# Making the low halves of three node blocks behind the attention instead of within it

## The diff under test

VectorE no longer makes the low halves of blocks 0, 1 and 2 inside the unit loop. Those of blocks 0 and 1 come directly behind its last max/min, that of block 2 behind the three steps that take the last block's results, and ahead of the last block's norm. TensorE, which before waited for all three ahead of the second layer, now waits for one low half ahead of tile 0, for the second ahead of tile 8 (`LT` is 8) and for the third ahead of tile 16.

```diff
--- before.py
+++ after.py
@@ -56,7 +56,7 @@
     NORM, POWER = 5, 3
     POWER_AT = 15
 
-    SUMS_AT, BACK_AT, TAKE_AT, STATS_AT, NORMALISE_AT, LOW_AT = 2, (2, 4, 7), (5, 7, 10), 13, 18, 24
+    SUMS_AT, BACK_AT, TAKE_AT, STATS_AT, NORMALISE_AT = 2, (2, 4, 7), (5, 7, 10), 13, 18
     EAT_AT, SCALE_AT = 3, (4, 8)
 
     CASTS = 1, 1, 2, 2, 2, 2, 2, 4, 4, 4, 4, 4
@@ -541,12 +541,16 @@
 
             pe.wait_ge(l1_loaded[0], 16)
             pe.wait_ge(raw_made, HEADS * UNITS)
-            pe.wait_ge(parts1_ready, BLOCKS - 1)
+            pe.wait_ge(parts1_ready, 1)
             pe.wait_ge(back_taken, BACKS * (BLOCKS - 1))
             for k in range(BACKS):
+                if 4 * k == LT:
+                    pe.wait_ge(parts1_ready, 2)
                 members(0, 4 * k, 4 * k + 4)
                 back(BLOCKS - 1, k, (BACK, 4, 5)[k])
-            members(0, 4 * BACKS, LATER).then_inc(l1_begun, 1)
+            members(0, 4 * BACKS, 2 * LT)
+            pe.wait_ge(parts1_ready, BLOCKS - 1)
+            members(0, 2 * LT, LATER).then_inc(l1_begun, 1)
             pe.wait_ge(l1_loaded[1], 16)
             pe.wait_ge(back_taken, BACKS * BLOCKS)
             pe.sem_inc(passed, 1)
@@ -983,11 +987,13 @@
                     k = n - STOPS[g] - STATS_AT
                     if 0 <= k < NORM:
                         att_norm(g, k)
-                    if n == STOPS[g] + LOW_AT:
-                        finish_low(g)
-
+
+
+            finish_low(0)
+            finish_low(1)
             for k in range(BACKS):
                 finish(BLOCKS - 1, k, (BACK, 4, 5)[k])
+            finish_low(2)
             for k in range(NORM):
                 att_norm(BLOCKS - 1, k)
             finish_low(BLOCKS - 1)
```

## The program it belongs to

```python
def _L0_gnn_ref(x, adj, kernels, att_kernels):      # H = 2 heads, F = 64
    conv = jnp.einsum('nd,hdf->hnf', x, kernels)
    a_self = jnp.einsum('hnf,hf->hn', conv, att_kernels[:, :F])
    a_neigh = jnp.einsum('hnf,hf->hn', conv, att_kernels[:, F:])
    scores = jax.nn.elu(a_self[:, :, None] + a_neigh[:, None, :], alpha=1.0)
    mask = jnp.exp(adj * NEG_BIG) * NEG_BIG
    p = jax.nn.softmax(scores + mask[None, :, :], axis=-1)
    out = jnp.einsum('hnm,hmf->hnf', p, conv)
    return out.transpose(1, 0, 2).reshape(N, H * F)

def _L1_gnn_ref(X, H):
    msg = jnp.matmul(H.T, X)
    inv_deg = 1.0 / H.sum(axis=0)
    inv_deg = jnp.where(jnp.isinf(inv_deg), 0.0, inv_deg)
    return msg * inv_deg[:, None]

x = _layernorm(x + _L0_gnn_ref(x, adj, ...), axis=-1)
x = _layernorm(x + _L1_gnn_ref(x, adj), axis=-1)
x = _layernorm(x + _L2_gnn_ref(x, adj, L2_gnn_weight), axis=-1)
x = _layernorm(x + _L3_gnn_ref(x, adj, ...), axis=-1)
```

## Baseline

| what | us |
|---|---|
| median of 3 runs (881.65 to 881.77) | 881.77 |
| the profiled execution: its own time | 882.42 |
| the profiled execution: its span | 880.6 |
| busy in the span: TensorE 90% | 790.8 |
| VectorE 61% | 533.2 |
| ScalarE 52% | 462.2 |
| GpSimd 52% | 459.2 |

### Its profile

One profiled execution on the slowest core, in us unless ns is written; L12 is line 12 of the kernel. 1 busy time (PEld: TensorE's weight loads), 2 busy tenths in 40 slices (PEclk: granted clock), 3 DMA queues, 4 the chain that ended last, 5 costly groups with the idle time before them and its releaser, 6 DMA issues.

```text
span 880.6 us, 12205 instructions
## 1 busy us (share of the span) xinstructions
PE 790.8 (90%) x4542; PEld 342.8 (39%) x4542; DVE 533.2 (61%) x913; ACT 462.2 (52%) x661; POOL 459.2 (52%) x332
## 2 busy tenths in 40 slices
PE   6589898988789888998889999999999999999982
PEld 6111222212112121221113888885555554444442
DVE  4799999999999999999995252423112120000017
ACT  2778888779687796877964222121131222221244
POOL 1799999999899998998986011100001000000002
PEclk9799999999999998999999999999999999999996
DMA  9748989998879691540000265649567475574402
GB/s 163 85 63 136 102 98 112 122 149 132 88 153 95 102 115 24 130 110 1 1 0 13 74 182 130 177 110 191 96 139 149 95 161 125 100 172 111 95 0 96
DMA packets 249987, 92.40 MB, mean 105 GB/s; under 512 B 199312, under 2 KB 244048, under 8 KB 249936
## 3 DMA queue, kind: packets, MB, share of 16 engines
q1 hardware_dynamic: 236848, 74.75, 37.7%
q0 software_dynamic: 12672, 16.78, 20.8%
q10 hardware_dynamic: 416, 0.20, 0.1%
HBM read 89.59 MB, written 18.91 MB: 123 GB/s over the span
## 4 chain that ended last, share of the span: by engine, by line
PE 50%; DVE 25%; ACT 9%; issue 8%; POOL 5%; DMA 2%; POOLq 0%; SPq 0%; DVEq 0%; ACTq 0%
PE ps L576 25%; DVE xring L909 16%; PE ps L523 13%; ACT ps L673 7%; DVE ps L902 6%; PE ps L483 4%; POOL xring L389 4%; PE ps L491 2%; DMA xn<-in_x 2%; ACT xn L697 1%; PE ps L611 1%; PE ps L612 1%; PE ps L597 1%; PE ps L598 1%; PE ps L586 1%
## 5 line engine op out<-in xcount | busy, mean ns | idle before, releaser
L389 POOL TENSOR_TENSOR xring<-xring,mring 128x512 f32<-128x512 f32 (+1 forms) x256 | 400.5, 1598 | 20.4 <-DVE xring L909 19.5
L673 ACT ACTIVATE ps<-ea_row,e_bias,sc 128x512 f32<-128x512 f32 (+1 forms) x398 | 339.4, 892 | 87.2 <-DVE xring L909 87.0
L909 DVE SCALAR_TENSOR_TENSOR xring<-ea_row,floor_r,ps 128x1024 f32<-128x1024 f32 x256 | 317.7, 1278 | 6.1 <-DVE ps L902 0.5
L483 PE MATMUL ps<-xring,convx 128*64 128x512 f32 x1024 | 259.2, 628 | 60.5 <-POOL xring L389 54.2
L483 PEld LDWEIGHTS ps<-xring,convx 128*64 128x64 f32 x1024 | 64.1, 139 | 244.4 <-POOL xring L389 137.4
L376 POOL TENSOR_TENSOR rstd<-var,minus_half 128x4 f32<-128x4 f32 (+1 forms) x20 | 22.7, 1136 | 228.0 <-DVE var L931 228.0
L491 PE MATMUL ps<-xring,eb 128*32 128x512 f32 x1024 | 139.9, 619 | 0.0
L523 PE MATMUL ps<-parts_a,stream 128*128 128x257 f16 x1024 | 114.1, 274 | 0.0
L576 PE MATMUL ps<-stream,ea_row 128*128 128x512 fp8e4 x512 | 113.0, 379 | 0.0
L576 PE MATMUL ps<-stream,parts_a 128*128 128x512 fp8e4 x512 | 113.0, 379 | 0.0
L523 PEld LDWEIGHTS ps<-parts_a,stream 128*128 128x128 fp8e4 x1024 | 99.9, 98 | 14.2 <-issue 0.8
(11 more groups left out here) (111 smaller groups left out, 376.0 us busy)
## 6 DMA issues: line engine op xcount, KB each, us to landing
stream<-adj SPq DMA_DIRECT2D x7, 2048.0 KB, 10.2
adj<-in_adj POOLq DMA_DIRECT2D x10, 1024.0 KB, 17.4
adj<-in_adj POOLq DMA_DIRECT2D x10, 512.0 KB, 12.3
ea_row<-a_rows SPq DMA_DIRECT2D x6, 512.0 KB, 5.2
xn<-in_x SPq DMA_DIRECT2D x4, 512.0 KB, 9.1
out<-xn SPq DMA_DIRECT2D x8, 256.0 KB, 2.1
stream<-adj SPq DMA_DIRECT2D x1, 1536.0 KB, 7.7
adj<-in_adj POOLq DMA_DIRECT2D x4, 256.0 KB, 15.2
```

The source lines that it names most:

```text
L389: nc.gpsimd.tensor_tensor(rest, rest, mask_of(n, cols), ALU.mult).then_inc(p_made, 1)
L483: last = nc.tensor.matmul(ps[c * F:(c + 1) * F, 4 + h, :], convx[:, u, h, :], xring[:, n % XB, r * GW:(r + 1) * GW], start=u == 0, stop=u ...
L673: nc.scalar.activation(e_half(h)[:, c0:c1], ea_row[:, b % 2, h, c0:c1], ACT.Exp, bias=e_bias[:, h, u:u + 1], scale=sc[:, h, u:u + 1]).then ...
L909: nc.vector.scalar_tensor_tensor(out=xring[:, n % XB, h * BW:(h + 1) * BW], in0=ea_row[:, b % 2, h, :], scalar=floor_r[:, h, u:u + 1], in1 ...
```

## Forecast, written ahead of the run

The prediction took the attention's close chain of VectorE, GpSimd and TensorE as the bound, GpSimd having almost no slack. Its terms, -11.5 us there and +1.1 us of TensorE's wait, gave -10.4 us: 871.4 us, range 867.5 to 875.

## Measured

The edit saved 1.3% of the run time.

| | before | after |
|---|---|---|
| median, us | 881.71 (881.50 to 881.77) | 869.92 (869.34 to 871.71) |
| ratio to before, with its 95% interval | | 0.9868 (0.9856 to 0.9880) |
| span of the profiled execution, us | 880.6 | 868.2 |

The change made the kernel faster by 11.8 us, 1.3%. The prediction was 871.4 us. The two profiled executions lie 12.4 us apart, as that of the kernel before took 882.42 us, 0.7 more than its median.

What follows compares the result with a forecast made beforehand.

Steps and rivals of the forecast that it cites:

- That the low half waits for GpSimd: Attention: block 2's low half ended 1.09 us after GpSimd ran out of work, as if it could only run then.
- What the stops are worth: Attention: removing three stops of GpSimd behind the low halves was to gain 11.5 us together.
- two counts: Attention, three stops: 9.5 us counted by GpSimd's idle time, 13.4 us counted by VectorE's delay.
- the 2 us: Attention: VectorE's extra lead fills 2 us of GpSimd's other 10.0 us idle time, capped by ring and block turn.
- That the first two low halves cost nothing behind the attention: Behind the attention: ready at about 476.9 and 478.1, before TensorE's last product ends at 478.73; nothing lost.
- That TensorE waits for the third: Second layer: block 2's low half ends at 488.15, TensorE reaches its first tile at 487.1 and waits 1.1 us.
- The last block's low half: Behind the attention: slides from 497.8 to 499.0, costing nothing, as TensorE has tiles to do until 501.4.
- The other side, 884 us: TensorE or mask loads pace the attention, VectorE's lead is worthless, low halves delay TensorE: about 884 us; slower 0.03.

## Afterwards

### Why the prediction was right

Main cause of the outcome: inside the attention, where VectorE is the busiest engine (107.8 of 110 us in block 2 of the kernel before) and GpSimd waits for it, each of three low halves (what the fp16 rounding of a block's values left; the value and its high half are both in SBUF, so two inputs in SBUF) held VectorE until GpSimd had worked off the mask products that stood in line. They took 5.5, 4.0 and 3.9 us, 13.4 in all, for 1.13 to 1.23 us of work each. Made behind the last max/min, the first two wait and run while GpSimd and TensorE do the last unit. GpSimd's last product came 13.2 us sooner, 12.4 of it by the low halves, TensorE lost 0.9 us later, and the median fell from 881.71 to 869.92 us.

**That the low half waits for GpSimd: right.** The prediction read it from one coincidence, a low half that ended 1.09 us after GpSimd's last product. The other two in the kernel before ended 1.08 and 1.09 us after it, and two runs show the wait. With the second input taken from PSUM the same operation, in two halves, ran in 2 x 0.68 us beside a busy GpSimd, and the kernel took 872.26 us. With all three low halves one behind the other in one place of the attention they took 6.19 us instead of 13.4, and the kernel took 875.77 us: the wait is paid once, the work 1.13 us each time.

**What the stops are worth: right in kind, sized 0.9 us too low.** The prediction had two counts, 9.5 us by the idle time of GpSimd and 13.4 us by the delay of VectorE, and took 11.5: the idle time, and 2 us for the lead that VectorE gains. The end of GpSimd's last product moved by 13.2 us, but 0.8 us of that was gained ahead of the first low half, where both kernels run the same code. What the three low halves gave is 5.44, 3.74 and 3.23 us, 12.4 in all, between the two counts. Of GpSimd's idle time behind VectorE 9.5 us fell away behind the low halves and 1.9 us at later places, so the 2 us were well judged; the remaining 1.0 us lies in shorter products and in gaps too short for the timeline.

Each low half counts by its own place. VectorE has the finishing of a block to do beside its 32 units, and there, some 50 to 60 us later, the kernel before has GpSimd wait again, for 0.70 and 0.91 us, while in the changed kernel VectorE's lead covers it. So nearly the whole 5.5 us that the first low half holds VectorE counts. With it alone put back the kernel took 876.42 us, 6.5 more than the changed one, and GpSimd's last product came 5.6 us later, 5.3 of it by the low half, though GpSimd stood idle behind it for only 3.2 us. Behind the third there is no such place before the attention ends, and it counts by GpSimd's idle time alone: 3.2 of 3.9 us.

**That the first two low halves cost nothing behind the attention: right.** They were expected 1.2 and 2.4 us behind GpSimd's end and came at 1.1 and 2.2, ahead of TensorE's need.

**That TensorE waits for the third: right.** 1.1 us expected ahead of tile 16, 0.88 measured. The last block's low half became ready at 485.4 us, ahead of its tiles' turn: TensorE didn't wait for it. So the sum should have read -12.4 + 0.9 = -11.5 us instead of -11.5 + 1.1 = -10.4; the two profiled executions differ by 0.8 us more, the spread ahead of the first low half. How TensorE waits isn't where the gain is: with all three low halves behind the last max/min and one wait the kernel took 870.82 us.

**The other side, 884 us:** it needed VectorE's lead to be worthless, with TensorE or the mask loads as the pace of the attention. GpSimd's last product came 13.2 us sooner with the same loads, so it was not so; and two of the three low halves ahead of TensorE's next stage cost it nothing.

**What a theory put up later had wrong:** that each such instruction, however small, pays a stop. With each low half cut into eight pieces, one in a unit, the first took 3.0 us (4.6 in the first of the three blocks) and the seven others 0.35 us each, and the kernel took 884.73 us in one run, where 920 to 930 were expected. Only what meets a line of products waits for it.

### What to carry to other kernels

Where VectorE and GpSimd work side by side, look for VectorE instructions with two inputs in SBUF that take several times their usual duration, and see whether they end a fixed time behind GpSimd's last instruction: 3.92 against 1.23 us, and 1.09 us behind it, was the sign here. Such an instruction is cheap where GpSimd's line is empty or another engine's work covers the wait, and with one input in PSUM; gathered in one place, several pay the wait once. The gain lies between the idle time of the engine behind (9.5 us here) and the delay of the one ahead (13.4 us): it nears the delay where the follower would wait again later, as behind the first low half, and the idle time where the stage ends first, as behind the third. And compare the same instruction of both traces ahead of the first place that the change touches, here 0.8 us apart, before putting a whole difference down to the change.

### What the runs showed of the hardware

An instruction of VectorE that waits is passed by a GpSimd product that was in line before the running one ended: in the kernel before, the low half of block 2 was begun at 447.12 us, in a product of 446.69, and had to let pass that of 447.82 as well. The Trainium skill, in SBUF — State Buffer, section "SBUF: two separate sides", has the engine that starts first hold the shared ports for its whole instruction, and the other blocked. The traces agree that the loser is fully blocked (an eighth of a low half took 3.0 us there, and 0.35 where no product was in line), but show a longer wait than to the end of the running product. Whether GpSimd keeps the ports between products that follow each other without a gap, or wins them anew, no run here tells.

GpSimd's issue of casting DMA transfers held such an instruction up too, in the one case that shows it by itself. With each low half in eight pieces, the first piece was begun at 221.97 us, and from 221.63 to 223.15 GpSimd only issued two casts. The piece, which elsewhere takes 0.35 us, didn't run in that time; it ended at 226.56.

Two of the three stops were also followed by a fall of TensorE's clock. The first eight matmuls behind each stop, in the kernel before:

```profile
233.44 1.94 PE L483 MATMUL ps<-xring,convx 128*64 128x512 f32 x8 [3.54 <-POOL xring L389]
...
344.99 3.68 PE L483 MATMUL ps<-xring,convx 128*64 128x512 f32 x8 [3.55 <-POOL xring L389]
...
456.47 3.40 PE L483 MATMUL ps<-xring,convx 128*64 128x512 f32 x8 [3.53 <-POOL xring L389]
```

The stretch around the third, in the kernel before and then in the kernel after (us; then busy us of PE, PEld, DVE, ACT, POOL; granted clock; DMA share; GB/s):

```profile
440.00:460.00 20.00, 16.28 (x86) 3.59 (x88) 19.54 (x17) 13.85 (x18) 16.82 (x12) 0.92 0.00 0
```

```profile
440.00:460.00 20.00, 18.25 (x100) 4.19 (x102) 19.79 (x20) 14.86 (x17) 20.00 (x13) 1.00 0.00 1
```

TensorE stood idle for 3.5 us behind each stop. Behind the first its next eight matmuls took 1.94 us, as at the full clock of 2.4 GHz; behind the second and the third they took 3.68 and 3.40 us, and from 344 to 351 us the granted clock was 0.51, which is the level of 1.2 GHz. TensorE caught up before the attention ended: its last matmul there ended 3.0 us behind GpSimd's last product in both kernels (478.73 and 475.74, 465.49 and 462.50), so this wasn't on the path. In the kernel after the clock is whole in this stretch, but it fell elsewhere without a stop, as from 226.6 to 230.0 us (0.50).
